# GpSimd's wait for free row slots, taken for groups of steps in the gathers of a graph attention kernel

**Profiler page.** The page is one execution under the profiler, slowest core; times in us unless marked ns, Lnnn a source line. Parts: engine busy times, 40 slices in busy tenths (PEclk is TensorE's granted clock), DMA queues, the critical chain, the costliest instruction groups (busy, mean ns, idle before and its releaser), DMA issues. The chain is left out here.

```text
span 2298.8 us, 41448 instructions
## 1 busy us (share of the span) xinstructions
PE 1896.1 (82%) x7640; PEld 1402.1 (61%) x7641; DVE 1813.3 (79%) x2558; ACT 1475.4 (64%) x8358; POOL 1519.6 (66%) x1521
## 2 busy tenths in 40 slices
PE   6799898984698888868799999973998888869997
PEld 5576666663485555546576666642775555547876
DVE  7488888888897777767598888888987777787894
ACT  2188888886686666642298888873976666642222
POOL 2177777776677777741477777776677777746753
PEclk9899999996799999989899999985999999979999
DMA  8688889887677777767689898886677777751111
GB/s 295 220 282 290 283 290 288 290 278 215 187 209 211 210 210 211 210 209 248 239 282 288 287 288 288 289 263 204 190 210 211 210 210 209 211 189 56 55 40 51
DMA packets 199803, 511.87 MB, mean 223 GB/s; under 512 B 37739, under 2 KB 60395, under 8 KB 199349
## 3 DMA queue, kind: packets, MB, share of 16 engines
q0 software_dynamic: 114976, 377.05, 54.6%
q1 hardware_dynamic: 81876, 128.80, 16.2%
q10 hardware_dynamic: 2880, 5.24, 0.7%
HBM read 451.59 MB, written 59.06 MB: 222 GB/s over the span
## 5 line engine op out<-in xcount | busy, mean ns | idle before, releaser
L815 POOL DMA_INDIRECT coll_rows<-v_rows,coll_index x704 | 666.5, 947 | 228.3 <-issue 202.8
L815 POOL DMA_INDIRECT all_work<-k_rows,all_work x704 | 671.4, 954 | 216.0 <-issue 188.0
L1253 PE MATMUL coll_banks<-coll_ev,coll_hot 128*128 128x260 f32 x2816 | 690.6, 394 | 129.8 <-DVE all_work L1326 111.2
L1112 ACT ACTIVATE all_work<-all_work 128x64 f32<-128x64 f32 x2752 | 662.9, 242 | 146.1 <-DVE all_work L1023 143.1
L1253 PEld LDWEIGHTS coll_banks<-coll_ev,coll_hot 128*128 128x128 f32 x2816 | 516.2, 191 | 304.0 <-DVE all_work L1326 229.4
L1396 ACT ACTIVATE coll_ev<-coll_rows,coll_e_now 128x64 f32<-128x64 f32 x2112 | 541.2, 334 | 214.0 <-DMA coll_rows<-v_rows,coll_index 213.8
L1023 DVE TENSOR_TENSOR all_work<-score_q_ps,all_work 128x1024 f32<-128x1024 f32 x352 | 429.4, 1220 | 123.1 <-DMA all_work<-k_rows,all_work 85.7
L1112 ACT ACTIVATION_READ_ACCUMULATOR all_work<-all_work 128x1 f32 x2752 | 515.2, 187 | 0.0
L988 PE MATMUL score_q_ps<-score_q,score_hot 128*128 x1408 | 416.0, 419 | 85.7 <-DVE score_hot L1014 51.3
L1314 DVE TENSOR_TENSOR coll_ev<-coll_rows,coll_banks 128x640 f32<-128x640 f32 x352 | 287.8, 818 | 133.5 <-DMA coll_rows<-v_rows,coll_index 130.4
L988 PEld LDWEIGHTS score_q_ps<-score_q,score_hot 128*128 128x128 f32 x1408 | 265.2, 196 | 197.3 <-issue 152.1
(11 more groups left out here) (243 smaller groups left out, 2266.8 us busy)
## 6 DMA issues: line engine op xcount, KB each, us to landing
score_xt<-x_turned SPq DMA_DIRECT2D x42, 512.0 KB, 6.4
x_turned<-keys_xt SPq DMA_DIRECT2D x40, 512.0 KB, 4.6
all_work<-k_rows,all_work POOLq DMA_INDIRECT x704, 4.6
score_local<-local_dst SPq DMA_DIRECT2D x176, 64.0 KB
coll_rows<-v_rows,coll_index POOLq DMA_INDIRECT x704, 3.7
k_rows<-keys_k_out SPq DMA_DIRECT2D x40, 256.0 KB, 3.7
score_skip<-in_x SPq DMA_DIRECT2D x40, 256.0 KB, 4.7
v_rows<-score_v_out SPq DMA_DIRECT2D x40, 256.0 KB, 4.3
```

The source lines that it names most:

```text
L815: nc.gpsimd.indirect_dma_start(rows[:, slot, t, :], None, table, at).then_inc(arrived[slot], 16)
L1112: last = nc.scalar.activation(at, at, ACT.Copy, accum_out=tally[:, s // HALF, s % HALF * TPS + t, h - heads:h - heads + 1])
L1253: last = nc.tensor.matmul(sums[s % SUMS][:, part, :], m, ev[:, s % EVS, t, part * AGG // 2:(part + 1) * AGG // 2], start=t == 0, stop=t == ...
```

**Starting point.**

| what | value |
|---|---|
| time, median of 3 runs | 2303.58 us (2300.79 to 2304.72) |
| the profiled execution, its time | 2300.58 us |
| the profiled execution, its span in the trace | 2298.8 us |
| busy TensorE / VectorE / ScalarE / GpSimd | 1896.1 / 1813.3 / 1475.4 / 1519.6 us |
| score stage of layer 0, from its first to its last gather | about 107 to 550 us |
| collecting stage of layer 0, the same | about 559 to 1005 us |
| score stage of layer 1, the same | about 1120 to 1562 us |
| collecting stage of layer 1, the same | about 1571 to 2017 us |

**Reference program.**

```python
N, E, H, D, C, L = (2500, 40000, 8, 64, 512, 2)
for l in range(L):
    q = (x @ Wq[l] + bq[l]).reshape(N, H, D)
    k = (x @ Wk[l] + bk[l]).reshape(N, H, D)
    v = (x @ Wv[l] + bv[l]).reshape(N, H, D)
    a = (q[dst] * k[src]).sum(-1) * scale
    amax = segment_max(a, dst)
    e = exp(a - amax[dst])
    alpha = e / (segment_sum(e, dst)[dst] + 1e-16)
    agg = segment_sum(alpha[:, :, None] * v[src], dst).reshape(N, C)
    x = agg + (x @ Ws[l] + bs[l]) + enc
x = layer_norm(x, ln_g, ln_b)
x = relu(x @ W1 + b1) @ W2 + b2 + x
...
```

**Patch.**

`gather_rows` gets a parameter `together`. At every step whose number within the group of eight is a multiple of `together`, GpSimd waits until the slots of that many steps are free and raises `asked` (which nobody waits for) once; at the other steps it does neither. It is 2 in the score stages (8 // 4) and 4 in the collecting stages (16 // 4). The gathers, the rings and the consumers are as before.

```diff
-def gather_rows(..., wait_index, asked, arrived, rows_used):
+def gather_rows(..., wait_index, asked, arrived, rows_used, together):
...
         wait_index(half, turn, times)
         for s in range(HALF):
-            for used in rows_used:
-                pool.wait_ge(used, HALF * half + s + 1)
-            pool.sem_inc(asked, 1)
+            if s % together == 0:
+                for used in rows_used:
+                    pool.wait_ge(used, HALF * half + s + together)
+                pool.sem_inc(asked, 1)
             slot = (HALF * turn + s) % ring
             for t in range(TPS):
                 at = bass.IndirectOffsetOnAxis(ap=index[:, turn, s * TPS + t:s * TPS + t + 1], axis=0)
                 nc.gpsimd.indirect_dma_start(rows[:, slot, t, :], None, table, at).then_inc(arrived[slot], 16)
...
                 gather_rows(nc, k, pool, k.k_d, rows, index, 1, first_index,
-                            ..., asked, k.k_in, [multiplied])
+                            ..., asked, k.k_in, [multiplied], RING // 4)
...
                 gather_rows(nc, k, pool, k.v_d, rows, index, TURNS - 1, first_index,
-                            ..., asked, k.v_in, [ev_dve, ev_act])
+                            ..., asked, k.v_in, [ev_dve, ev_act], V_RING // 4)
```

More of the change, by code:

```diff
@@ L790, in side_product, with gather_rows @@
     return nc.tensor.matmul(out, xt[:, a, c, :], w[b][:, c, :], start=c == 0 and n == 0, stop=False)
-def gather_rows(nc, k, pool, table, rows, index, held, first_index, wait_index, asked, arrived, rows_used):
+def gather_rows(nc, k, pool, table, rows, index, held, first_index, wait_index, asked, arrived, rows_used, together):
     sources = k.src_t[:].rearrange("p s t -> p (s t)")
@@ L867, in _ @@
                 gather_rows(nc, k, pool, k.k_d, rows, index, 1, first_index,
-                            lambda half, turn, times: pool.wait_ge(index_ready, half + 1), asked, k.k_in, [multiplied])
+                            lambda half, turn, times: pool.wait_ge(index_ready, half + 1), asked, k.k_in, [multiplied], RING // 4)
             @block.sync
@@ L1191, in _ @@
                 gather_rows(nc, k, pool, k.v_d, rows, index, TURNS - 1, first_index,
-                            lambda half, turn, times: pool.wait_ge(index_in[turn], 16 * (times + 1)), asked, k.v_in, [ev_dve, ev_act])
+                            lambda half, turn, times: pool.wait_ge(index_in[turn], 16 * (times + 1)), asked, k.v_in, [ev_dve, ev_act], V_RING // 4)
             @block.sync
```

**Effect.** The kernel needs nearly the same time, 0.44% more.

| | before | after |
|---|---|---|
| time, median of 10 runs | 2304.68 us (2299.91 to 2309.2) | 2315.22 us (2312.36 to 2318.53) |
| ratio | | 1.0044, 95% interval 1.0034 to 1.0055 |
| the profiled execution, its time and span | 2300.58 us, 2298.8 us | 2317.2 us, 2315.4 us |
| instructions of the profiled execution | 41448 | 40592 |

The account below looks back on a forecast made before the run. GpSimd's issuing of gathers was taken as the bound. Waiting for step 3 at the full ring adds 5.3 us (layer 0) and 5.7 us (layer 1), score stages about 0: +11 us, giving 2314.5 us, range 2309 to 2319.

Parts of the forecast that it names:

- the gathers set the pace of the stage: Gathering stages: GpSimd's issue of gathers bounds the kernel at 2.5 us a step, so what delays GpSimd delays the end.
- the removed waits are worth nothing: Score and collecting stages: removing 88 and 132 steps' waits per stage gains nothing; idle before a gather is 0.31 us in both.
- The rival of 0.025 us for each of 440 waits: Both stages: semaphore instructions cost issue time, so removed waits give back 11 us, ending at 2304 us; chance of faster 0.05.
- later groups find their slots free: Collecting stages behind the full ring: consumers drain it faster than 2.5 us a step, so the delay is not won back.
- 0 or a few stalls: Score stages: about 0 change, at most a few stalls, since two slots of eight are asked for well after their use.

**Why the prediction was right.**

The prediction was 2314.5 us, a loss of 11 us; measured were 2315.22 us and a ratio of 1.0044 (1.0034 to 1.0055).

**The main cause, outright.** GpSimd paces both gathering stages: in the kernel before, 1402 of its 1408 gathers follow the one ahead after 0.30 or 0.31 us, and the other six are the first of each stage and the first behind a full ring in each layer. When the ring of 16 steps is full and the weighing begins, GpSimd stands idle until slots come free; with the change it waits for four steps to be weighed and not for one. That made its idle time there 11.84 and 12.01 us instead of 6.64 and 6.17 us in the two layers, 11.0 us more, and each of the following 320 gathers, the end of the stage and all that comes after it moved back by as much. With only the first sixteen steps behind the full ring waited for singly again and the rest of the change kept, the kernel took 1.0001 (0.9992 to 1.001) times as long as before; with groups of eight the idle times rose to 19.39 and 20.01 us and the time to 1.0111 times.

**The step "the gathers set the pace of the stage".** Right. Behind the full ring 320 gathers took 399.79 us before and after in layer 0, which is 1.25 us each: 0.95 us of issue and 0.30 us to the next. VectorE and ScalarE run faster than that as long as rows lie ready, and then wait for rows again and again (in the kernel before VectorE 214 times, for 130.4 us); a later start of the gather is therefore not made good. VectorE's timeline shows the first of its weighings in layer 0 that waited for a row, before and then after:

```profile
685.92 0.82 DVE L1314 TENSOR_TENSOR coll_ev<-coll_rows,coll_banks 128x640 f32<-128x640 f32 x1 [0.26 <-DMA coll_rows<-v_rows,coll_index]
```

```profile
680.66 0.82 DVE L1315 TENSOR_TENSOR coll_ev<-coll_rows,coll_banks 128x640 f32<-128x640 f32 x1 [0.48 <-DMA coll_rows<-v_rows,coll_index]
```

The weighing began at 603.42 us before and at 605.29 us after. So the stock of rows lasted VectorE 82.5 us before and 75.4 us after: the late gather was first covered by the full ring, and then the consumers stood still for it. That the same wait would cost nothing with consumers slower than GpSimd is shown by no run here.

**The step "the removed waits are worth nothing".** Right. The time between two gathers is 0.30 us within a step, where there never was a wait, and at the start of a step. With the score stages alone in groups of two the ratio was 0.9995 (0.9986 to 1.0004); with all the change but its first waits, 846 instructions fewer, at most 1.8 us were saved net. The rival of 0.025 us for each of 440 waits, 11 us, does not stand: that kernel leaves out 416 of them, and 1.8 us is at most 0.004 us for each. The trace shows what a wait is made of. These are its rows of the sequencer, the part of GpSimd that reads the program and waits for counters (duration in ns, shortest, median and longest), of the register and semaphore instructions of the lines that wait and raise `asked`, before and then after:

```profile
L810 POOLq ALU_OP  x588: 32/32/45, 107.4 to 1959.7; - x196
L811 POOLq EVENT_SEMAPHORE  x704: 17/30/591, 106.4 to 1999.7; - x176
```

```profile
L811 POOLq ALU_OP  x172: 32/32/45, 110.4 to 1963.8; - x172
L812 POOLq EVENT_SEMAPHORE  x264: 17/17/43, 108.5 to 2003.8; - x132
```

There is one semaphore instruction for each of the 704 steps before. It carries the waits of the step, for both counters in the collecting stages, and raises `asked`; at nearly all steps a register instruction with the count stands ahead of it. The trace shows no wait on the gathers themselves. The change took out 440 semaphore and 416 register instructions, together the 856.

```
before: [register] [semaphore: waits, raises asked] [gather] [gather] [register] [semaphore: waits, raises asked] ...
after:  [register] [semaphore: waits, raises asked] [gather] x8 [register] ...   (collecting stage)
```

They cost nothing because the sequencer gets through them ahead of the gathers, while earlier ones are still under way. The semaphore instruction of the eighteenth step in layer 0 of the kernel before ran from 605.96 to 606.40 us, inside the gather that started at 605.62 us, and with the second gather of the seventeenth step (606.87 us) still to come. The Trainium skill, page Perfetto Trace Analysis, section "DMA Instruction — SWDGE (GPSIMD)", says that such a DMA instruction is pushed into a hardware wait queue, after which the sequencer is ready to decode the next instruction. The trace agrees: the instructions between two steps add nothing to the 0.30 us. The prediction had argued from the same mean idle time in the two kinds of stage, of which one waits for a counter more. Since both counters hang on one instruction, that comparison could not have shown a price; the same 0.30 us within a step and between steps does show that there is none.

**The step "later groups find their slots free".** Right. Behind the first gather after the full ring no gather of the collecting stages had more than 0.31 us of idle before it. The nearest call was the second group of four in layer 0: its last step was weighed by 619.93 + 0.81 = 620.74 us, so with 0.84 us its gather could have started at 621.58 us, and it started in its turn at 623.15 us.

**The sizes.** The gather after the full ring was forecast 5.3 and 5.7 us later; counted from the first gather of the stage it was 5.35 and 5.85 us later. The 0.8 us from the end of the weighing to the issue was 0.84 us in both layers. What the forecast took from the trace without naming it is that over a third of these five microseconds is not weighing. Between steps 2 and 3 VectorE stands still until TensorE has made the sums (line 1253) that VectorE's next instruction needs, 2.42 us in layer 0 before and 2.70 us after:

```profile
608.71 0.70 DVE L1326 TENSOR_TENSOR all_work<-all_work,coll_banks 128x520 f32 x1 [2.42 <-PE coll_banks L1253]
```

```profile
610.88 0.69 DVE L1327 TENSOR_TENSOR all_work<-all_work,coll_banks 128x520 f32 x1 [2.70 <-PE coll_banks L1254]
```

A price worked out as three more of VectorE's weighings, 0.81 us each, would have come out at less than half of what was measured. The forecast "0 or a few stalls" for the score stages came out as 0: GpSimd's idle time before their gathers is 216.0 us in both kernels.

**What two spans alone would have said.** The two profiled executions differ by 16.6 us, more than the loss. About 5 us of that lie behind the last gather, in a stretch that lasted 281.7 us in the one trace of the kernel before and 286.2 us or more in the four others, those of the kernel after and of three variants of it, two of which are as fast as the kernel before. For a change of 0.4% the windows around the change say more than two spans.

**What to carry to other kernels.**

Ask a wait in a producer two things: how often it is met late, and what the producer then owes. Here it held the producer up once in a collecting stage, at the moment when a full ring begins to empty, and since the producer sets the pace, the microseconds of that one wait counted in full (5.2 and 5.8 us), while taking out 416 others saved nothing that could be measured. Waiting for a group of slots makes that start later by the time in which the consumer works off the rest of the group, its own pauses included. So a coarser wait was free here where the slots had long been free, and cost where the ring was full.

**What was not expected of the hardware.**

How even the pace is. Behind the full ring 320 indirect gathers of 128 rows of 2 KB took between 399.62 and 400.09 us in both layers of all five kernels (before, after, and the three variants), with waits for single steps, groups of four or groups of eight between them; the core moved 209 GB/s at a DMA share of 0.72 to 0.73. The DMA engines had room left at that pace, as the score stages show: there they are busy to 0.86 to 0.87 and move 277 to 278 GB/s, and the gathers take the same 0.95 + 0.30 us.
